# Other result banks and another place in the order for adapter first sums and mixed results, and a new engine order in the head

## What was changed

- First sums ("S") of windows 4 to 13 go to bank 2; the turned mixed results ("M") go to bank 3, those of their last layer to bank 5. TensorE waits until the group's own results have left these banks, and waits for the adapters before the group writes there.
- VectorE's addition of a first sum moves from the next spot, between norm and residual addition, to the end of the spot in which the window starts.
- In the head, TensorE turns the second 512 rows before the first scores; ScalarE copies them before the first exponential and takes the third chunk's high part between the two half results; VectorE builds the role tables first and then takes three chunks' low parts.
- The load of the fourth weight chunk waits for the first 512 rows alone, that of the fifth for the second 512.
- The low parts of the attention result wait for the high part of their own half.

```diff
-        filled = {b: sem(f"filled{b}") for b in (6, 7)}
-        emptied = {b: sem(f"emptied{b}") for b in (6, 7)}
+        filled = {b: sem(f"filled{b}") for b in (2, 3, 5, 6, 7)}
+        emptied = {b: sem(f"emptied{b}") for b in (2, 3, 5, 6, 7)}
...
-        def bank_of(kind, w):
-            return {"U": 6, "T": 7, "S": 6, "D": 7, "M": 7}[kind]
+        def bank_of(kind, w, layer=0):
+            if kind == "S" and w >= SLOTS:
+                return 2
+            if kind == "M":
+                return 3 if w % SLOTS + 4 * layer < HB - 2 else 5
+            return {"U": 6, "T": 7, "S": 6, "D": 7}[kind]
...
                     if n == EARLY:
                         for t in range(GT):
                             sp.wait_ge(first_rows_in[t], 16)
+                    if n == EARLY + 1:
                         sp.wait_ge(x_in[1], 16 * GT)
...
             first_half("Y", 0)
+            chunks(2, 3)
             first_half("Y", 1)
-            chunks(2, 3)
+            attention_part("X", 1)
             attention_part("S", 0)
-            attention_part("X", 1)
             chunks(3, 4)
...
                 if stage_name == "B":
-                    dve.wait_ge(at_hi_ready, VB * (g + 1))
                     for vb in range(VB):
+                        dve.wait_ge(at_hi_ready, VB * g + vb + 1)
...
             def before(wave, spot):
...
-                for w in starts(wave, spot - 1):
-                    slot, b = slot_of(w), bank_of("S", w)
-                    dve.wait_ge(slot.rows_in, 16 * row_loads(w, 0))
-                    dve.wait_ge(filled[b], use["S", w, 0] + 1)
-                    if w >= SLOTS:
-                        dve.wait_ge(slot.stored, 16 * (w // SLOTS))
-                    dve.tensor_tensor(slot.x[:, :], bank[b][:, 0:V], slot.up_bias[:, :], ALU.add).then_inc(emptied[b], 1)
...
             def after(wave, spot):
...
+                for w in starts(wave, spot):
+                    slot, b = slot_of(w), bank_of("S", w)
+                    dve.wait_ge(slot.rows_in, 16 * row_loads(w, 0))
+                    dve.wait_ge(filled[b], use["S", w, 0] + 1)
+                    if w >= SLOTS:
+                        dve.wait_ge(slot.stored, 16 * (w // SLOTS))
+                    dve.tensor_tensor(slot.x[:, :], bank[b][:, 0:V], slot.up_bias[:, :], ALU.add).then_inc(emptied[b], 1)
...
             sorted_roles()
-            dve.wait_ge(first_rows_in[GT - 2], 16)
-            chunks(0, 2)
             sorted_tables()
-            chunks(2, 3)
+
+            dve.wait_ge(half_y_done, 1)
+            chunks(0, 3)
             attention_part("S", 0)
...
             def part(step, n, g):
...
                         elif n == HB:
                             pe.wait_ge(mod_summed, VB * g)
+                            for b in (2, 3):
+                                if used_after[g][b]:
+                                    pe.wait_ge(emptied[b], used_after[g][b])
                         else:
                             pe.wait_ge(at_lo_ready, VB * NG)
                             pe.wait_ge(cms_copied, VB * g)
+                            if used_after[g - 1][5]:
+                                pe.wait_ge(emptied[5], used_after[g - 1][5])
...
             def half(wave, spot):
                 for w, layer in downs(wave, spot):
                     if w in MIXED:
-                        b = bank_of("M", w)
-                        pe.wait_ge(emptied[b], use["M", w, layer])
+                        b = bank_of("M", w, layer)
+                        if b == 3:
+                            pe.wait_ge(mod_summed, VB * wave)
+                        else:
+                            pe.wait_ge(cms_copied, VB * (wave + 1))
+                        pe.wait_ge(emptied[bank_of("D", w)], use["D", w, layer] + 1)
+                        if use["M", w, layer]:
+                            pe.wait_ge(emptied[b], use["M", w, layer])
                         pe.transpose(bank[b][:, 0:P], hidden_rows[:, :], ident[:, :]).then_inc(filled[b], 1)
                 for w in starts(wave, spot):
                     b = bank_of("S", w)
+                    if b == 2:
+                        pe.wait_ge(mod_summed, VB * wave)
...
             first_half("Y", 1)
+            attention_part("X", 1)
             attention_part("S", 0)
-            attention_part("X", 1)
             attention_part("Y", 1)
```

More of the change, by code:

```diff
@@ L350, in turned @@
             return [(w, at // 4 + 1) for w, at in turns(wave, spot) if at % 4 == 3 and 1 <= at // 4 + 1 < LAYERS]
-        def bank_of(kind, w):
-            return {"U": 6, "T": 7, "S": 6, "D": 7, "M": 7}[kind]
+        def bank_of(kind, w, layer=0):
[4 more added lines that the diff above has]
+            return {"U": 6, "T": 7, "S": 6, "D": 7}[kind]
         use, order = {}, {}
         used = {b: 0 for b in filled}
+        used_after = {}
         kinds = {k: 0 for k in "UDMST"}
@@ L364, in build @@
                                        [("T", *t) for t in turned(wave, spot)]):
-                    use[kind, w, layer] = used[bank_of(kind, w)]
+                    use[kind, w, layer] = used[bank_of(kind, w, layer)]
                     order[kind, w, layer] = kinds[kind]
-                    used[bank_of(kind, w)] += 1
+                    used[bank_of(kind, w, layer)] += 1
                     kinds[kind] += 1
+            used_after[wave] = dict(used)
         items = sorted((n, w, layer) for (kind, w, layer), n in order.items() if kind == "D")
@@ L716, in after @@
                             read_by = next(m[1:] for m, n in order.items() if m[0] == "M" and n == order["M", w, layer] - 1)
-                            act.wait_ge(filled[b], use["M", *read_by] + 1)
+                            act.wait_ge(filled[bank_of("M", *read_by)], use["M", *read_by] + 1)
                         act.activation(hidden_rows[:, :], bank[b][:, 0:KD], ACT.Copy).then_inc(emptied[b], 1)
@@ L728, in half @@
                     if w in MIXED:
-                        b, n = bank_of("M", w), order["D", w, layer]
+                        b, n = bank_of("M", w, layer), order["D", w, layer]
                         act.wait_ge(filled[b], use["M", w, layer] + 1)
@@ L1225, in after @@
                 for w, layer in ups(wave, spot):
-                    n, b = order["U", w, layer], bank_of("D", w)
-                    pe.wait_ge(emptied[b], use["M" if w in MIXED else "D", w, layer] + 1)
+                    n = order["U", w, layer]
+                    if w in MIXED:
+                        pe.wait_ge(emptied[bank_of("M", w, layer)], use["M", w, layer] + 1)
+                    else:
+                        pe.wait_ge(emptied[bank_of("D", w)], use["D", w, layer] + 1)
                     if use["U", w, layer]:
```

## The computation

```python
attn = softmax((x @ Wq) @ (x @ Wk).T * scale)
attn_out = attn @ (x @ Wv) @ Wp + bp
cms = gelu(attn_out @ cW1 + cb1) @ cW2 + cb2 + one_hot(code)
mod = gelu(concat([attn_out, cms]) @ mW1 + mb1) @ mW2 + mb2
x = clip(x + cms + mod, 0, 1)
for W_down, b_down, W_up, b_up, gamma, beta in adapters:      # three layers, weights by role
    y = x + gelu(x @ W_down[role] + b_down[role]) @ W_up[role] + b_up[role]
    x = layernorm(y) * gamma[role] + beta[role]
```

## Baseline

| | us |
|---|---|
| time, median of 3 runs (388.98 to 391.95) | 390.05 |
| profiled execution, its own time | 389.6 |
| its span | 387.8 |
| TensorE (PE) busy | 351.9 (91%) |
| VectorE (DVE) busy | 201.2 (52%) |
| ScalarE (ACT) busy | 167.2 (43%) |
| GpSimd (POOL) busy | 67.9 (18%) |
| PE busy in 200 to 270 us / 270 to 340 us / 340 to 370 us | 65.23 / 63.88 / 27.36 |
| PE's share of the chain that ended last | 69% |

### Profiler output for the unedited kernel

One profiled execution on the slowest core, in us unless ns is written; L12 is line 12 of the kernel. 1 busy time (PEld: TensorE's weight loads), 2 busy tenths in 40 slices (PEclk: granted clock), 3 DMA queues, 4 the chain that ended last, 5 costly groups with the idle time before them and its releaser, 6 DMA issues.

```text
span 387.8 us, 6519 instructions
## 1 busy us (share of the span) xinstructions
PE 351.9 (91%) x2206; PEld 279.8 (72%) x2206; DVE 201.2 (52%) x516; ACT 167.2 (43%) x333; POOL 67.9 (18%) x95
## 2 busy tenths in 40 slices
PE   3969999999999899999999979989978999899873
PEld 2746688677776667788676757757868998889752
DVE  5164266322342746564374646544666777663564
ACT  3444685332552454534155444333344444454221
POOL 1710400000030101012310110022312135110311
PEclk9999999999999999999999999999999999999999
DMA  6459990381010231321266982514534445258001
GB/s 208 146 196 319 123 150 7 73 192 36 2 54 0 66 98 56 98 67 41 73 189 181 262 259 70 171 41 147 147 110 126 150 132 161 61 166 320 33 0 30
DMA packets 30660, 46.16 MB, mean 119 GB/s; under 512 B 4889, under 2 KB 15330, under 8 KB 30626
## 3 DMA queue, kind: packets, MB, share of 16 engines
q1 hardware_dynamic: 28834, 41.67, 39.1%
q0 software_dynamic: 1440, 3.93, 3.2%
q10 hardware_dynamic: 352, 0.13, 0.1%
HBM read 43.61 MB, written 4.48 MB: 124 GB/s over the span
## 4 chain that ended last, share of the span: by engine, by line
PE 69%; DVE 14%; ACT 7%; issue 5%; POOL 4%; DMA 1%; DVEq 0%; POOLq 0%; ACTq 0%
PE bank L290 9%; PE bank L292 9%; PE bank L291 9%; PE bank L1215 7%; PE bank L1220 6%; PE bank L1216 6%; PE bank L1145 4%; PE bank L1235 3%; PE bank L1119 3%; PE bank L1256 3%; POOL rstd L622 2%; DVE h_lo L913 2%; ACT h_full L700 2%; ACT h_hi L704 2%; PE bank L1279 2%
## 5 line engine op out<-in xcount | busy, mean ns | idle before, releaser
L700 ACT ACTIVATE h_full<-bank,bias 128x512 f32<-128x512 f32 (+1 forms) x80 | 48.2, 602 | 119.6 <-PE bank L292 107.2
L913 DVE TENSOR_TENSOR h_lo<-h_full,h_hi 128x512 fp32r<-128x512 f32 (+1 forms) x80 | 46.8, 584 | 63.0 <-ACT h_hi L704 58.5
L622 POOL TENSOR_TENSOR rstd<-var_eps,minus_half 128x1 f32<-128x1 f32 x42 | 30.1, 716 | 186.4 <-DVE var_eps L976 186.0
L704 ACT ACTIVATE h_hi<-h_full 128x512 fp32r<-128x512 f32 (+1 forms) x80 | 43.7, 546 | 2.6
L966 DVE TENSOR_TENSOR window_y<-bank,window_x 128x256 f32<-128x256 f32 x42 | 17.8, 423 | 50.0 <-PE bank L1235 38.9
L1215 PE MATMUL bank<-h_hi,m_hi 128*128 128x512 f32 (+1 forms) x80 | 31.1, 398 | 0.7 <-ACT h_hi L704 0.6
L1215 PE MATMUL bank<-h_hi,c_hi 128*128 128x512 f32 (+1 forms) x80 | 31.0, 396 | 0.8 <-ACT h_hi L704 0.6
L290 PE MATMUL bank<-at_hi,c_hi 128*128 128x512 f32 (+1 forms) x80 | 29.6, 370 | 0.7 <-DVE at_lo L904 0.7
L290 PE MATMUL bank<-at_hi,m_hi 128*128 128x512 f32 (+1 forms) x80 | 29.8, 373 | 0.0
L594 POOL DMA_INDIRECT xr<-in_x,row_idx x16 | 16.9, 1056 | 71.9 <-PE bank L1138 60.6
L291 PE MATMUL bank<-at_hi,m_lo 128*128 128x512 f32 (+1 forms) x80 | 28.2, 353 | 0.0
(11 more groups left out here) (188 smaller groups left out, 713.5 us busy)
## 6 DMA issues: line engine op xcount, KB each, us to landing
adapter_w<-packed_w SPq DMA_DIRECT2D x48, 256.5 KB, 3.6
adapter_rows<-packed_rows SPq DMA_DIRECT2D x36, 256.0 KB, 3.5
mixed_w<-packed_w SPq DMA_DIRECT2D x12, 256.5 KB, 5.0
stage<-in_L_cond_mW SPq DMA_DIRECT2D x6, 512.0 KB, 7.1
stage<-in_L_cond_cW SPq DMA_DIRECT2D x4, 512.0 KB, 4.6
last_w<-packed_w SPq DMA_DIRECT2D x2, 769.5 KB, 5.1
up_bias<-in_L_cond_b_up SPq DMA_DIRECT2D x12, 128.0 KB, 6.3
adapter_rows<-packed_rows SPq DMA_DIRECT2D x24, 64.0 KB
```

The source lines that it names most:

```text
L622: pool.tensor_tensor(slot.rstd[:, :], slot.var[:, :], minus_half[:, :], ALU.pow)\
L700: act.activation(h_full[:, n % 2, rows], bank[n % 2][:, rows], ACT.Gelu, bias=bias[:, b:b + 1])\
L704: act.activation(h_hi[:, n % 2, rows], h_full[:, n % 2, rows], ACT.Copy).then_inc(h_hi_ready, 1)
L913: dve.tensor_tensor(h_lo[:, n % 2, rows], h_full[:, n % 2, rows], h_hi[:, n % 2, rows].bitcast(F32), ALU.subtract).then_inc(h_lo_ready, 1)
```

## A guess before measuring

The prediction took TensorE, busy 91% of the span, to set the end. Its terms, 8 us in the waves plus 1 and 0.7 less 0.5 in the head, made about 9 us: 381 us, range 376 to 387.

## Measured

Run time went down by 3.7%.

The changed kernel takes 375.83 us (median of 4 runs, 374.07 to 377.02) against 389.63 us of the kernel before on the same chip (4 runs); the ratio is 0.963, 95% interval 0.959 to 0.967. The time fell by 13.8 us.

A forecast was written before the change was run, and what follows sets the result against it.

The forecast's parts named there:

- The main cause: In the waves, TensorE's longest waits: up-projections for another window's first sum (6.8 us), turns for a mixed window's GELU (4.0 us).
- three quarters ... as kept: In the waves, about 8 of 10.8 us of waits stay removed; the rest returns as waits in short-row stages.
- The 0.7 us for low parts per half: In the head, the first half's low part starts after one ScalarE pass instead of two: 0.7 us gained.
- The earlier copy: In the head, ScalarE copies the second rows once turned, near 24.05 instead of 25.14 us: about 1 us gained.
- half a microsecond for the fourth weight chunk: In the head, the fourth weight chunk now travels beside the second gather: half a microsecond lost.
- The way to a slower kernel: VectorE stalls on first sums in each of fourteen windows, the gather comes late: about 394 us; slower by over 1%: 0.04.

## Review

### Why the prediction was right in direction and too small

The forecast was 381 us, 376 to 387, and the time was 375.83 us: the way was right, and the gain of 13.8 us was half as large again as the 9 us forecast.

**The main cause, foreseen.** TensorE set the end and waited in the waves for two things: an up-projection for another window's first sum in the bank it shares, and a turn for a mixed window's GELU. Both waits (7.2 us counting a small one left out, and 4.0 us) are gone in the changed kernel. Putting the first sums back where and when they were, and nothing else, took the time from 375.83 to 382.75 us with all the waits on them; giving the kernel before the new banks for the mixed results alone took it from 389.86 to 385.0 us. These two parts are worth 6.9 and 4.8 us. The head alone, given to the kernel before, brought 3.1 us. The three add up to 14.8 us, 1.0 more than the whole; each of them is known to within 1 to 2 us.

**The step that failed: "three quarters ... as kept".** The prediction took 8 of 10.8 us, because in the short-row stages waits were to return behind norms and turns. None did, and this term came out as 12.4 us. The waits there had been the very chain of GpSimd's power, the norm and the first sum, 0.73, 0.48 and 0.42 us one behind the other; once the first sum no longer stood behind the norm, the up-projection needed none of the three, and a discount for tightness had nothing to act on. Either half of the measure left some: with the earlier addition alone three waits of 0.3 us stayed in these stages, with the other bank alone one of 0.5 us came up. By the starts of the same TensorE instructions, the waves gained these 12.4 us: 9.1 at first sums and 4.7 at mixed turns, less 1.1 at a new wait for mixed weights and 0.3 elsewhere.

**A size below the waits.** Each removed wait gave about 0.2 us more than its recorded idle: 1.46 for 1.30 us at one up-projection, 1.17 for 1.01 us at the mixed turns. Undisturbed matmuls of 256 columns start 0.12 us apart and overlap; one that waits begins after its forerunner has ended, and the overlap is lost. The Trainium skill says so in "TensorE: Matmul & The Clock Gate", section "Step-by-step: what each phase is for": the drain of one matmul overlaps the fill of the next. By that rule, the trace agrees: a matmul recorded as 0.28 us long is followed by the next after 0.12 us.

**The head: 2.5 us at the first hidden block instead of 1.2.** The 0.7 us for low parts per half came as forecast. The earlier copy was taken as 1 us with the rows landing at 22.9 us, less half a microsecond for the fourth weight chunk beside the gather. In fact the rows landed 0.7 us sooner and their product started 1.8 us sooner. Some of this is the execution: in two other profiles of the old head the product started at 25.64 and 25.66 instead of 26.26 us, and the first hidden block at 38.58 and 38.51 instead of 39.15 us, so the new head is worth 1.9 to 2.5 us there. What the fourth weight chunk cost is therefore not shown. The reason for the earlier landing is a line that the prediction passed over: VectorE's low parts now wait for the attention's first half results, and the first of them began when the gather's last issue was already 0.4 us under way. When they were put back at their early place, GpSimd's last issue took 1.71 instead of 0.95 us and the rows were turned at 22.93 again. The Trainium skill, page "SBUF — State Buffer", section "SBUF: two separate sides", tells of a port pair that VectorE and GpSimd share as an exclusive lock: a VectorE instruction with two inputs in SBUF, as a low part is, and a GpSimd instruction that reads SBUF keep each other out, and whichever starts first has the pair. By that rule, the trace agrees in one order: an issue that began 0.3 us into a low part ended 0.8 us after it, and so did the two stretched issues of the kernel before. In the other order it does not: the low part that began 0.4 us into an issue took its usual 1.22 us.

**What was given back, unforeseen.** In the profiled executions 1.5 us of the head's gain went between 60 and 70 us, where TensorE had 0.5 of its clock (1.2 of 2.4 GHz) for 6.8 us instead of 3.4 (a mean of 0.83 instead of 0.91 over 20 us). Three kernels with the new head do the same work up to there: the changed one had 6.8 us, the one with the first sums put back 3.4 us, the head alone none. So this is the spread of executions and no cost of the head. Whether the whole change lowers the clock is not shown: its mean was 0.988 to 0.992 over four executions, and 0.988 to 0.998 over 18 of the kernel before.

**The way to a slower kernel** that the prediction named was that VectorE would stall on first sums. It waits for their transposes a little longer, 7.2 us in four waits instead of 5.8 in three, but TensorE has no wait behind it.

### What to carry to other kernels

Where a shared result bank holds an engine up, follow who empties it: a short addition queued behind a norm made the busiest engine wait for the whole norm, and either an earlier place or another bank took most of that away. Do not discount a removed wait for "tightness" without naming the instruction that would take it over, and price a TensorE wait from start to start of its matmuls, since the recorded idle leaves out the lost overlap. Before moving VectorE's work in time, look at what GpSimd issues at that moment.

### What the runs showed of the hardware that was not expected

- GpSimd's issue of an indirect gather takes 0.95 us alone, and 1.03 to 1.83 us, nine times in five profiles, where a two-input VectorE subtraction of 128x1024 was already running; each of the nine ended 0.8 us after the subtraction did. A subtraction that started 0.14 to 0.59 us after an issue did not stretch it (0.95 us), nor was it itself longer (1.22 us).
- TensorE's granted clock fell to 0.5 for 3.4 or 6.8 us from 62 to 67 us on, at the end of the down-bias products or behind them, in seven of eight profiled executions, although TensorE had no idle time there, and stayed at full in that of the head alone. It also fell at 222 to 224 us in the two kernels whose TensorE waited 1.7 and 2.2 us there for mixed weights, and not in the changed kernel, which had waited 1.0 us; and once each at 26, 354 and 365 us in three of the eight. Over executions of the kernel before, the mean clock ran from 0.988 to 0.998 and the time from 388.7 to 392.8 us.
- The sixteen products that fold weights in the head took 3.7 to 6.7 us by the execution: they start 0.43 us apart and then 0.22, and the fall came at another moment in each profile, in two of eight before these products. With the old head the first hidden block came at 39.15 us where they took 5.8 us, and at 38.5 to 38.6 us where they took 5.1; in the three profiles with the whole new head it came at 36.6 to 36.7 us, with 5.5 to 6.7 us for them.
- The wait for mixed weights came out as 1.0 us in the changed kernel and as 0.3 us in the one with only the head's low parts moved back, with the same work in the waves. The earlier addition alone had 1.7 us of it and the other bank for first sums alone 2.2 us; the kernel before and the head alone had none. Why those loads land early or late was not tried, nor whether a kernel that runs ahead in the waves pays for it there.
